# Concurrent matmul tiles paired by kind: maxima, maxima, scores, scores in place of one of each

## What was changed

In beats that have both kinds, TensorE's order in a half beat goes from maxima, scores, maxima, scores to maxima, maxima, scores, scores. Heads within the quad are taken 0, 1, 2, 3 by both kinds (1, 3, 0, 2 and 0, 2, 1, 3 before), so that neighbours of one kind lie on opposite row halves. VectorE and ScalarE take the tiles of their kind in the new head order. Banks, waits and the number of instructions stay as they are. Beats with only one kind keep their sequence but for the head order.

```diff
-MAXIMA_ORDER = (1, 3, 0, 2)
-SCORES_ORDER = (0, 2, 1, 3)
+MAXIMA_ORDER = (0, 1, 2, 3)
+SCORES_ORDER = (0, 1, 2, 3)
@@ run(), TensorE
                         for j in range(QUAD):
-                            if M:
+
+                            if M and E:
+                                if j % 2 == 0:
+                                    for k2 in (j, j + 1):
+                                        maxima_tile(*M[0], stage(*M[0]), M[1], k2)
+                                else:
+                                    for k2 in (j - 1, j):
+                                        score_tile(*E, stage(*E), b, k2)
+                            elif M:
                                 maxima_tile(*M[0], stage(*M[0]), M[1], j)
-                            if E:
+                            elif E:
                                 score_tile(*E, stage(*E), b, j)
                             if j == (1 if M else 3) and pending:
```

## The computation

```python
q, k, v = (_split_heads(_lin(hidden_states, W, b)) for W, b in ((Wq, bq), (Wk, bk), (Wv, bv)))
attn = jax.nn.softmax(jnp.einsum('bhsd,bhtd->bhst', q, k) * SCALE, axis=-1)
output = _lin(_merge_heads(jnp.einsum('bhst,bhtd->bhsd', attn, v)), Wo, bo)
rq = _split_heads(_lin(output, Wrq, brq))
rk = _split_heads(_lin(past_states, Wrk, brk))
rv = _split_heads(_lin(past_states, Wrv, brv))
rattn = jax.nn.softmax(jnp.einsum('bhsd,pbhtd->pbhst', rq, rk) * SCALE, axis=-1)
recursive_output = _merge_heads(jnp.einsum('pbhst,pbhtd->pbhsd', rattn, rv)).mean(axis=0)
gate = _sigmoid(_lin(jnp.concatenate([output, recursive_output], axis=-1), Wg, bg))
s = output * (1.0 - gate) + recursive_output * gate
h = _silu(xn @ wg.T) * (xn @ wu.T)
out = x + s * _silu(h @ wd.T)
```

## The kernel as it stood

| | before |
|---|---|
| median of 3 runs | 1534.99 us |
| profiled execution | 1534.09 us |
| its span | 1532.3 us |
| TensorE matmul busy | 1464.3 us (96%) |
| VectorE busy | 1377.2 us (90%) |
| ScalarE busy | 1258.0 us (82%) |
| GpSimd busy | 621.1 us (41%) |
| granted TensorE clock, mean | 0.993 of full |
| chain that ended last | TensorE 72%, VectorE 21%, ScalarE 3% |
| VectorE idle before reductions, ended by a maxima tile | 64.6 + 32.9 us |
| ScalarE idle before exponentials, ended by a score tile | 175.2 us |

### Profiler output for the unedited kernel

One profiled execution on the slowest core, in us unless ns is written; L12 is line 12 of the kernel. 1 busy time (PEld: TensorE's weight loads), 2 busy tenths in 40 slices (PEclk: granted clock), 3 DMA queues, 4 the chain that ended last, 5 costly groups with the idle time before them and its releaser, 6 DMA issues.

```text
span 1532.3 us, 28192 instructions
## 1 busy us (share of the span) xinstructions
PE 1464.3 (96%) x9680; PEld 435.1 (28%) x9680; DVE 1377.2 (90%) x2368; ACT 1258.0 (82%) x2585; POOL 621.1 (41%) x896
## 2 busy tenths in 40 slices
PE   7998999999999999999999999999999999999886
PEld 6522222222222222222222222222222222322222
DVE  6897999999999999999899999989999999999982
ACT  3386888888888888888888888888888889888886
POOL 4523424354433444453354443345443365302222
PEclk9999999999999999999999999999999999999998
DMA  6312533242433334243332524334243344213320
GB/s 139 74 37 65 105 91 87 68 95 73 104 86 95 87 89 99 68 108 89 87 80 82 112 72 98 91 88 86 76 102 85 95 89 116 63 39 81 90 73 31
DMA packets 128588, 130.09 MB, mean 85 GB/s; under 512 B 37056, under 2 KB 96576, under 8 KB 128448
## 3 DMA queue, kind: packets, MB, share of 16 engines
q1 hardware_dynamic: 128448, 128.31, 34.6%
HBM read 39.72 MB, written 34.01 MB: 48 GB/s over the span
## 4 chain that ended last, share of the span: by engine, by line
PE 72%; DVE 21%; ACT 3%; issue 2%; POOL 1%; SPq 1%; DMA 1%; ACTq 0%; POOLq 0%; DVEq 0%
PE CT L823 28%; PE MX L784 26%; DVE top_past L974 10%; DVE top_own L974 8%; PE Z L764 3%; PE Z L759 2%; ACT probs L869 2%; PE Z L761 1%; PE Z L750 1%; PE Z L756 1%; PE Z L752 1%; PE Z L736 1%; PE Z L739 1%; DVE hT L1017 1%; PE SC L806 1%
## 5 line engine op out<-in xcount | busy, mean ns | idle before, releaser
L869 ACT ACTIVATE probs<-SC 128x512 f32<-128x512 f32 x2024 | 1099.6, 605 | 179.2 <-PE SC L806 175.2
L974 DVE TENSOR_REDUCE top_own<-MX 128x1 f32<-128x512 f32 x1000 | 625.6, 682 | 66.8 <-PE MX L784 64.6
L974 DVE TENSOR_REDUCE top_past<-MX 128x2 f32<-128x512 f32 x1024 | 639.2, 683 | 38.4 <-PE MX L784 32.9
L784 PE MATMUL MX<-stack_k,stack_q 64*128 64x512 bf16 x1000 | 310.5, 383 | 19.1 <-DVE top_own L974 14.5
L806 PE MATMUL SC<-stack_q,stack_k 64*128 64x512 bf16 x1024 | 319.0, 382 | 0.3
L784 PE MATMUL MX<-stack_rk,stack_rq 64*128 64x512 bf16 x960 | 295.6, 382 | 9.6 <-DVE top_past L974 8.3
L806 PE MATMUL SC<-stack_rq,stack_rk 64*128 64x512 bf16 x960 | 300.0, 382 | 0.2
L823 PE MATMUL CT<-probs,past_values 128*32 128x512 f32 x2048 | 272.8, 605 | 7.6 <-ACT probs L869 4.8
L823 PE MATMUL CT<-probs,values 128*32 128x512 f32 x2048 | 273.6, 606 | 1.0
L1123 POOL CAST top_parts_own<-top_own 128x32 bf16<-128x32 f32 x32 | 6.7, 209 | 355.0 <-DVE top_own L974 354.9
L784 PEld LDWEIGHTS MX<-stack_k,stack_q 64*128 64x128 bf16 x1000 | 61.1, 94 | 309.4 <-DVE top_own L974 279.2
(11 more groups left out here) (148 smaller groups left out, 1426.2 us busy)
## 6 DMA issues: line engine op xcount, KB each, us to landing
u_d<-U SPq DMA_DIRECT2D x92, 256.0 KB, 3.2
stack_q<-parts_q SPq DMA_DIRECT2D x128, 128.0 KB, 3.2
stack_k<-parts_k SPq DMA_DIRECT2D x128, 128.0 KB, 3.3
stack_rq<-parts_rq SPq DMA_DIRECT2D x120, 128.0 KB, 3.3
ctx_past<-u_d SPq DMA_DIRECT2D x60, 128.0 KB
inv_past<-inv_d SPq DMA_DIRECT2D x60, 128.0 KB
x_in<-x SPq DMA_DIRECT2D x16, 256.0 KB, 3.9
g_d<-g_new SPq DMA_DIRECT2D x16, 256.0 KB, 3.7
```

The lines of the kernel that those rows point to most:

```text
L784: nc.tensor.matmul((MX[BANK[n]] if wide is None else (MX + SC)[wide])[:], qs[rows, pos, st * 128:(st + 1) * 128], ks[rows, pos, :], start= ...
L869: nc.scalar.activation(probs[:, beat % PBUF, u, :], (SC[BANK[n]] if wide is None else all_banks[wide])[:], ACT.Exp, scale=SCALE).then_inc( ...
L974: nc.vector.tensor_reduce(top[kind][:, half, :, u % 2, c, st], (MX[BANK[n]] if maxima_bank(s, n) is None else (MX + SC)[maxima_bank(s, n)] ...
```

## Timing with the edit

New time over old: 1.023, so slower.

The changed kernel takes 1570.47 us (median of 4 runs, 1569.07 to 1571.41) against 1534.62 us before (median of 4 runs): ratio 1.023, 95% interval 1.0214 to 1.0245, so 36 us slower. The prediction said 1568 us.

The account below looks back on a forecast made before the run. It saw the kernel close to three limits: TensorE 2.70 us, VectorE 2.89 us and a loop through ScalarE with 0.06 us free. Losses of 36 and 8 us made 44 us, three quarters 33 us, so 1568 us, range 1543 to 1600.

Parts of the forecast that it names:

- no engine's work changes, and pairs overlap as before: All engines: the change removes no instruction, and pairs on TensorE still share the array on opposite row halves, 0.22 us apart.
- VectorE gains nothing from an earlier second maxima tile: VectorE's reductions: first maxima tile comes at the same time, the second is needed only a reduction later; gain nothing.
- the exponentials start 0.22 us later and hold the value matmuls by 0.16 us: ScalarE loop: first score tile comes with the second pair, exponentials shift 0.22 us; less 0.06 us free, value matmuls wait 0.16 us.
- the hand-over from the last exponential to the value matmuls: Between ScalarE's last exponential and TensorE's value matmuls: estimated 0.1 us of the 0.16 us slack, leaving about 0.06 us free.
- The predicted 36 us for these short beats: The 14 short beats per sequence (q, k, v, o, rq, maxima transposes) lose 0.16 us each: 14 x 16 x 0.16 = 36 us.
- beats bound by VectorE lose only 0.04 us: The 12 ffn gate and up beats of a sequence lose some 0.04 us each, 8 us in all.
- VectorE's bound: In an ffn beat, VectorE's four reductions (2.48 us) plus the small operation (0.41 us) take 2.89 us.
- The second cost: Where the second maxima tile waits for a bank, both score tiles wait behind it and one runs unpaired; no size given.
- VectorE's backlog would leave three quarters of 44 us: Whole kernel: VectorE's backlog absorbs part of the summed 44 us loss, so three quarters, 33 us, was taken.
- The way to the other side: Where ScalarE holds a score bank, VectorE is fed sooner; as the only real bound, about 1528 us; chance of faster 0.07.

## Looking back

### Why the prediction was right in its time and uneven in its terms

**Main cause.** The change puts both score tiles of a half beat (two tiles of each kind) behind both maxima tiles, and TensorE took its instructions in order wherever the traces were looked at. This costs in two ways. First, score tiles now queue behind a maxima tile that waits for its bank, and one of them then runs alone on the array, up to 0.22 us each time. Second, the exponentials of the half beat behind the value matmuls start later and hold the next value matmuls. With only the half beat ahead of the value matmuls changed, the kernel took 1550.38 us (16 us more), and the old order with nothing but an earlier wait for the second maxima bank took 1550.20 us, so the 16 us are that queue. With only the half beat behind them changed, it took 1561.85 us (28 us more), ScalarE's part of the chain that ended last rose from 3% to 8%, its idle time ended by score tiles from 175.2 to 227.6 us, and the value matmuls that start 0.05 us after the last exponential's end from 97 of 472 to 312 of 463: the late exponentials. Together they cost 36 us, less than the 44 us of their sum, since time lost to one wait gives slack to the other. The beats with a q task show it: where the second maxima tile comes in time they took 2.70 us before and 2.77 us after, where it is late 3.09 and 3.30 us, and in the late ones the late exponentials alone cost nothing (3.09 us with only the half beat behind the value matmuls changed).

The Trainium skill, "TensorE: Matmul & The Clock Gate", section "Part 3: Packing small matmuls — row/col tiling" ("What overlaps and what doesn't"), says of tiles packed side by side, with pc for their place in the program, that "MATMULs are pc-monotone in start AND end — strict FIFO, no reordering". The trace agrees where it was looked at: in the changed kernel a score tile whose own bank was free started at 636.74 us together with the late maxima tile ahead of it, and not at 636.13 us with the first one.

**That no engine's work changes, and pairs overlap as before: right.** VectorE is busy 1382.9 us where it was 1377.2, ScalarE 1263.0 where it was 1258.0. TensorE's busy time rose by 41 us with the same instructions, since the row counts a stretch as busy whether one or two tiles run in it. With the exponentials and the reductions both halved, beats with an ffn, o, rq, k or v task take 2.70 to 2.71 us in either order, so a pair of one kind and the new order of heads cost at most 0.01 us in such a beat.

**That VectorE gains nothing from an earlier second maxima tile: right.** Its idle time ended by maxima tiles rose from 97.5 to 130.4 us.

**The step that the exponentials start 0.22 us later and hold the value matmuls by 0.16 us: right in kind, about twice too large a beat.** The score tiles start 0.22 us later, but the exponentials only 0.18 us (0.64 us after their half beat against 0.46): they followed the first score tile's start after 0.46 us before and 0.42 us now, and why is not shown. And the hand-over from the last exponential to the value matmuls takes 0.05 us (622.14 to 622.19 us in the changed kernel), not the 0.1 us I had assumed, so 0.11 us were free. 0.18 less 0.11 is 0.07 us: beats with k tasks went from 2.70 to 2.78 us, those with rq tasks from 2.71 to 2.78 us, the ones with o tasks from 2.76 to 2.79 us. Beats with q and v tasks and with transposes of the maxima grew more, by 0.14, 0.10 and 0.12 us on average, because many of them have the late maxima tile too. The predicted 36 us for these short beats was mis-sized for the late exponentials, which alone cost 28 us in all beats together.

**That beats bound by VectorE lose only 0.04 us: too low.** The 173 ffn gate and up beats of the trace grew by 0.06 us (2.78 to 2.84 and 2.79 to 2.85 us). Both costs meet there. The reading beneath was wrong as well: 2.89 us can't be VectorE's bound if these beats took less before. It adds 2.48 and 0.41 us, though the reductions start at 610.05 us and the small operation runs from 609.73 to 610.14; from the first reduction of the beat before (607.32 us) to that of this one (610.05 us) VectorE takes 2.73 us without a pause. The row of the kernel before that shows the first of these starts:

```profile
607.32 2.48 DVE L974 TENSOR_REDUCE top_past<-MX 128x2 f32<-128x512 f32 x4 [0.17 <-PE MX L784]
```

**The second cost, score tiles that wait behind a waiting maxima tile and run unpaired, was named without a price: this was the failed step.** It got no term in the sum. Counted in the trace of the changed kernel, score tiles that run alone hold 27 us, the growth in late value matmuls 9 us. With the fourth exponential of each beat cut to half its columns in both kernels, the late value matmuls all but disappear (1 us in sum or less) and the kernels are still 27.4 us apart. It could have been priced beforehand: the trace before has 103 of 472 half beats ahead of value matmuls whose second maxima tile comes more than 0.11 us late, and 103 x 0.22 us is 23 us.

**That VectorE's backlog would leave three quarters of 44 us.** 33 us against 36 measured. The agreement in the total is luck: a term for the late exponentials that was too large stands beside a term for the queue that was missing. It is no evidence for the sum, and no run tests the three quarters.

**The way to the other side, that VectorE is fed sooner where ScalarE holds a score bank: not seen.** The 1528 us given for it were not worked out from any row. The one group of beats that got shorter by more than 0.01 us is the gate's, from 3.19 to 3.15 us, and with 26 of them between 100 and 1450 us that is 1 us. That VectorE carried less backlog into them is argued, not shown.

### What to carry to other kernels

Where one engine feeds two readers through an in-order queue, alternate the two streams: each instruction that can wait should have as little as possible of the other stream behind it. Where tiles run in pairs, also ask what happens to the pairs when one member is late: a wait w costs up to the smaller of w and one tile (0.22 us here) in addition. Price every cost that you name, from the count of such waits in the trace before.

### What the runs showed of the hardware

Pairing on opposite row halves doesn't care whose tiles they are: tiles of one kind and of both kinds overlap alike, 0.22 us a pair. A halved reduction isn't half as long: 0.42 us for 256 columns against 0.68 us for 512, one following the other after 0.34 us against 0.60 us, and two halved exponentials take 0.66 to 0.70 us against 1.08 us for two full ones. So halving both readers did not remove the bank waits where two half beats follow at once, and left 19 us between the two orders. Two causes that sit in one loop do not add up: the queue alone 16 us, the late exponentials alone 28 us, 36 us together; with the fourth exponential halved, so that the exponentials are no longer late, the queue is worth 27 us.
